# First attention: queries and keys of two heads projected in one matmul, the keys' second halves brought over by DMA

### Which function is being tuned?

```python
def _L0_attn_ref(X, Wq, Wk, Wv, Wpost):
    Q = (X @ Wq).reshape(n, s, NUM_HEADS, KEY_WIDTH)
    K = (X @ Wk).reshape(n, s, NUM_HEADS, KEY_WIDTH)
    V = (X @ Wv).reshape(n, s, NUM_HEADS, VALUE_WIDTH)
    inv_sqrt_d = 1.0 / math.sqrt(KEY_WIDTH)
    raw_attn = jnp.einsum('bshe,bthe->bsth', Q, K * inv_sqrt_d)
    attn = jax.nn.softmax(raw_attn, axis=2)
    A = jnp.einsum('bsth,bthe->bshe', attn, V).reshape(n, s, NUM_HEADS * VALUE_WIDTH)
    A = jax.nn.gelu(A, approximate=False)
    return X + A @ Wpost
```

### What was edited?

The weights hold each head once, two heads side by side, so that P is now one projection for the queries of both heads (P0) and one for their keys (P1): two steps in a pair in place of four, each matmul of the same size. Head 0 comes out in partitions 0 to 63, head 1 in 64 to 127. ScalarE and VectorE split each P in two instructions of 64 partitions; VectorE writes the low query parts across to the other half. The keys' parts lie in one half only, and four DMAs from SBUF to SBUF (64 partitions x 4 KB each) bring `kh` and `kl` of each head to the other half; the first score of each head waits for them. The list of the second half has P in its first two places, and the scores begin one place earlier.

```diff
+    s_dp = [sem(f"a0_keys_doubled_{h}") for h in range(2)]
-        wqk, wv, wo = sb("wqk", [P, 2, 2, P]), sb("wv", [P, P]), sb("wo", [P, PAIRS, P])
+        wqk, wv, wo = sb("wqk", [P, 2, P]), sb("wv", [P, P]), sb("wo", [P, PAIRS, P])
...
-            second += [("B", kt)] + ([("P", kt)] + weighed if kt < 4 else
-                                     [("S", 2 * kt - 8)] + weighed + [("S", 2 * kt - 7)])
+            scores = [("S", n) for n in (2 * kt - 7, 2 * kt - 6) if 0 <= n < NS]
+            second += [("B", kt)] + ([("P", kt)] if kt < 2 else scores[:1]) + weighed + scores[1:]
...
             @block.sync
+                def double_keys(J):
+
+                    for h in range(2):
+                        own, other = (slice(0, WIDE), slice(WIDE, P))[::1 - 2 * h]
+                        sp.wait_ge(s_hi, J * 4 + h + 3)
+                        sp.dma_start(kh[other, h, :].bitcast(F32), kh[own, h, :].bitcast(F32)).then_inc(s_dp[h], 16)
+                        sp.wait_ge(s_lo, J * 4 + h + 3)
+                        sp.dma_start(kl[other, h, :].bitcast(F32), kl[own, h, :].bitcast(F32)).then_inc(s_dp[h], 16)
+
+                double_keys(0)
...
                         sp.dma_start(wv[:], d["L0_v"][bass.ds(p + 1, 1)].rearrange("a p f -> p (a f)")).then_inc(s_wv, 16)
+                        double_keys(it + 1)
...
-                def project(J, k, offset):
-
-                    if k == 0:
+                def project(J, r, offset):
+                    if r == 0:
                         pe.wait_ge(s_wq, 16 * (J + 1))
-                    h, r = k // 2, k % 2
-                    if k < 2:
-                        pe.wait_ge(s_P, J * 2 * NS + 2)
-                    else:
-                        pe.wait_ge(s_lo, J * 4 + k - 1)
+                    pe.wait_ge(s_P, J * 2 * NS + 2)
                     for c in range(2):
-                        mm = pe.matmul(score_ps[r][:, c * CH:(c + 1) * CH], wqk[:, h, r, :],
+                        mm = pe.matmul(score_ps[r][:, c * CH:(c + 1) * CH], wqk[:, r, :],
                                        t.HT[:, bass.ds(offset + c * CH, CH)], start=True, stop=True)
                     mm.then_inc(s_pj, 1)
...
                     if c == 0 and n < 2:
-                        pe.wait_ge(s_lo, J * 4 + n + 3)
+                        pe.wait_ge(s_lo, J * 4 + 2 * n + 2)
+                    if c == 0 and i == 0:
+                        pe.wait_ge(s_dp[j], J * 32 + 32)
...
-                def split_high(J, k):
-                    h, r = k // 2, k % 2
-                    act.wait_ge(s_pj, J * 4 + k + 1)
-                    dst = (qs, kh)[r][:, h, :]
-                    act.activation(dst, score_ps[r], ACT.Copy, scale=scale if r == 0 else 1.0).then_inc(s_hi, 1)
+                def split_high(J, r):
+                    act.wait_ge(s_pj, J * 2 + r + 1)
+                    for h in range(2):
+                        own = slice(h * WIDE, (h + 1) * WIDE)
+                        act.activation((qs, kh)[r][own, h, :], score_ps[r][own], ACT.Copy,
+                                       scale=scale if r == 0 else 1.0).then_inc(s_hi, 1)
...
-                def split_low(J, k):
-                    h, r = k // 2, k % 2
-                    dve.wait_ge(s_hi, J * 4 + k + 1)
-                    if r == 0:
-                        rows = qs[WIDE:, h, :]
-                        dve.scalar_tensor_tensor(rows, score_ps[0][WIDE:], scale, rows.bitcast(F32), ALU.mult,
-                                                 ALU.subtract).then_inc(s_lo, 1)
-                    else:
-                        dve.tensor_tensor(kl[:, h, :], score_ps[1], kh[:, h, :].bitcast(F32),
-                                          ALU.subtract).then_inc(s_lo, 1)
+                def split_low(J, r):
+
+                    for h in range(2):
+                        own, other = (slice(0, WIDE), slice(WIDE, P))[::1 - 2 * h]
+                        dve.wait_ge(s_hi, J * 4 + 2 * r + h + 1)
+                        if r == 0:
+                            dve.scalar_tensor_tensor(qs[other, h, :], score_ps[0][own], scale, qs[own, h, :].bitcast(F32),
+                                                     ALU.mult, ALU.subtract).then_inc(s_lo, 1)
+                        else:
+                            dve.tensor_tensor(kl[own, h, :], score_ps[1][own], kh[own, h, :].bitcast(F32),
+                                              ALU.subtract).then_inc(s_lo, 1)
...
```

More of the change, by code:

```diff
@@ L2195, in _ @@
                         it = b * PAIRS + p
-                        sp.wait_ge(s_pj, it * 4 + 4)
-                        sp.dma_start(wqk[:].rearrange("p h r f -> p (h r f)"),
-                                     d["L0_qk"][bass.ds(p + 1, 1)].rearrange("a p h r f -> p (a h r f)")).then_inc(s_wq, 16)
+                        sp.wait_ge(s_pj, it * 2 + 2)
+                        sp.dma_start(wqk[:].rearrange("p r f -> p (r f)"),
+                                     d["L0_qk"][bass.ds(p + 1, 1)].rearrange("a p r f -> p (a r f)")).then_inc(s_wq, 16)
                         sp.wait_ge(s_vp, it * 2 + 3)
                         sp.dma_start(wv[:], d["L0_v"][bass.ds(p + 1, 1)].rearrange("a p f -> p (a f)")).then_inc(s_wv, 16)
+                        double_keys(it + 1)
+                for h in range(2):
+                    sp.wait_ge(s_dp[h], 32 * (BATCH * PAIRS + 1))
                 sp.wait_ge(s_wv, 16 * (BATCH * PAIRS + 1))
@@ L2269, in _ @@
                 pe.wait_ge(s_one, 1)
-                for k in range(4):
-                    project(0, k, 0)
+                for r in range(2):
+                    project(0, r, 0)
                 for n in range(NS):
@@ L2330, in _ @@
                 act.sem_inc(s_ea, 1)
-                for k in range(4):
-                    split_high(0, k)
+                for r in range(2):
+                    split_high(0, r)
                 for n in range(NS):
@@ L2404, in _ @@
                 dve.sem_inc(s_at, 1)
-                for k in range(4):
-                    split_low(0, k)
+                for r in range(2):
+                    split_low(0, r)
                 for n in range(NS):
@@ L2503, in heads @@
     def heads(name):
-        return a(name).reshape(P, 8, 2, 64).transpose(1, 0, 2, 3)
+        return a(name).reshape(P, 8, P).transpose(1, 0, 2)
     wrap = np.arange(9) % 8
-    qk = np.stack([heads("L0_attn_Wq"), heads("L0_attn_Wk")], 3)
-    out["L0_qk"] = c(np.concatenate([qk, qk], 4)[wrap])
+    out["L0_qk"] = c(np.stack([heads("L0_attn_Wq"), heads("L0_attn_Wk")], 2)[wrap])
     out["L0_v"] = c(a("L0_attn_Wv").reshape(P, 8, P).transpose(1, 0, 2)[wrap])
```

### What did one profiled run look like?

One profiled execution on the slowest core, in us unless ns is written; L12 is line 12 of the kernel. 1 busy time (PEld: TensorE's weight loads), 2 busy tenths in 40 slices (PEclk: granted clock), 3 DMA queues, 4 the chain that ended last, 5 costly groups with the idle time before them and its releaser, 6 DMA issues. The chain is left out here.

```text
span 5111.8 us, 67589 instructions
## 1 busy us (share of the span) xinstructions
PE 4230.1 (83%) x21763; PEld 2228.2 (44%) x21763; DVE 3134.4 (61%) x6680; ACT 2383.1 (47%) x4327; POOL 784.3 (15%) x795
## 2 busy tenths in 40 slices
PE   6999999999999998794788896975788875995146
PEld 4555555555555554442333333332333334442035
DVE  5666566656666665444777666754676767227943
ACT  4555555555555554342455563522566551442012
POOL 0000000000000000232111212311222110330222
PEclk9999999999999999797788897986888887997558
DMA  1000000000000000000011100001110100000022
GB/s 41 5 6 5 5 5 5 7 3 7 5 5 5 6 5 11 9 8 30 35 50 45 44 19 14 8 15 43 44 43 28 46 20 1 11 7 4 0 85 75
DMA packets 68975, 103.30 MB, mean 20 GB/s; under 512 B 12736, under 2 KB 52288, under 8 KB 63808
## 3 DMA queue, kind: packets, MB, share of 16 engines
q1 hardware_dynamic: 66752, 96.92, 5.7%
q0 software_dynamic: 2048, 4.20, 0.3%
HBM read 75.01 MB, written 27.00 MB: 20 GB/s over the span
## 5 line engine op out<-in xcount | busy, mean ns | idle before, releaser
L1987 ACT ACTIVATE a_p<-PS 128x512 f32<-128x512 f32 (+3 forms) x1536 | 670.8, 491 | 475.7 <-PE PS L1878 467.5
L2325 ACT ACTIVATE a_p<-PS,a_nmax 128x1024 f32<-128x1024 f32 x520 | 580.0, 1115 | 478.9 <-DVE a_nmax L2382 465.4
L2382 DVE TENSOR_REDUCE a_nmax<-PS 128x1 f32<-128x1024 f32 x520 | 636.9, 1225 | 252.8 <-PE PS L2239 250.1
L2062 DVE TENSOR_REDUCE a_nmax<-PS 128x2 f32<-128x1024 f32 (+3 forms) x640 | 571.9, 902 | 324.9 <-PE PS L1888 319.1
L2265 PEld LDWEIGHTS PS<-ident,a_p 128*128 128x128 f32 x4096 | 451.5, 141 | 312.4 <-issue 241.3
L2265 PE MATMUL PS<-ident,a_p 128*128 128x128 f32 x4096 | 550.6, 277 | 12.5 <-issue 11.8
L2252 PE MATMUL PS<-a_blk,a_vst 128*64 128x512 f32 x2048 | 545.3, 616 | 0.0
L1878 PE MATMUL PS<-a_qs,a_ks 64*128 64x512 f32 (+3 forms) x1536 | 437.9, 484 | 121.7 <-DMA a_qs<-a_nmaxt 80.7
L2422 DVE COPY a_blk<-PS 128x512 f32<-128x512 f32 x512 | 352.0, 687 | 188.6 <-PE PS L2265 186.6
L1888 PE MATMUL PS<-a_ks,a_qs 64*128 64x512 f32 (+3 forms) x1536 | 357.8, 415 | 110.9 <-DMA a_qs<-a_qs 86.8
L1915 PE MATMUL PS<-a_p,a_vst 128*32 128x256 f32 (+2 forms) x4608 | 417.8, 438 | 13.9 <-ACT a_at L1995 12.2
(11 more groups left out here) (356 smaller groups left out, 5756.3 us busy)
## 6 DMA issues: line engine op xcount, KB each, us to landing
a_qs<-a_split SPq DMA_DIRECT2D x128, 128.0 KB
a_ks<-a_split SPq DMA_DIRECT2D x64, 256.0 KB
a_wqk<-in_L_qk SPq DMA_DIRECT2D x33, 256.0 KB, 2.6
a_split<-a_high SPq DMA_DIRECT2D x16, 512.0 KB
a_split<-a_low SPq DMA_DIRECT2D x16, 512.0 KB
f_w<-in_L_w SPq DMA_DIRECT2D x32, 128.0 KB, 2.1
a_qs<-a_nmaxt SPq DMA_DIRECT2D x256, 4.0 KB
f_sel_f<-in_gate_rows SPq DMA_DIRECT2D x3, 1024.0 KB, 4.8
```

The costliest lines, as they stand in the source:

```text
L1987: act.activation(probs[:, x % RING, j, 0:WIDTH[s]], filled(("T", it, s, j))[:, 0:WIDTH[s]], ACT.Exp, scale=scale).then_inc(s_tf, 1)
L2062: last = dve.tensor_reduce(nm[:, it % 2, place, 2 * p:2 * p + 2, i % 4], ps[:, :, 0:rest], AX, ALU.max, negate=True)
L2325: act.activation(probs[c][:, j, i, :], score_ps[n % 2], ACT.Exp, bias=nmax[:, NS * c + n:NS * c + n + 1], accum_out=sums[:, c, n:n + 1]).t ...
L2382: dve.tensor_reduce(nmax[:, NS * c + n:NS * c + n + 1], score_ps[n % 2], AX, ALU.max, negate=True).then_inc(s_mx, 1)
```

### How fast was the old version?

| what | value |
|---|---|
| time, median of 3 (lowest to highest) | 5098.07 us (5085.99 to 5104.14) |
| the profiled execution: time, span | 5113.55 us, 5111.8 us |
| TensorE matmul busy | 4230.1 us (83% of the span) |
| VectorE busy | 3134.4 us (61%) |
| ScalarE busy | 2383.1 us (47%) |
| granted TensorE clock, mean | 0.88 |
| first attention's projections in the trace | 46.4 to 1989 us |

### What was predicted before the run?

The prediction took TensorE to bound the first attention: 3.76 us of projections saved less 2.4 us of new waits gives about 1.4 us a pair, 45 us in 32 pairs, so 5053 us, between 5025 and 5088 eight times in ten.

### Did it help?

The edit hardly moved the run time (-0.48%).

The changed kernel took 5076.89 us (median of 15 executions, 5067.11 to 5083.81) against 5102.79 us for the kernel before (15 executions): 25.9 us less, a ratio of 0.9952 with a 95% interval of 0.9944 to 0.9961. It is faster, by half a per cent. The time lies inside the predicted range, but the gain is only about half of the 45 us forecast.

A forecast was written before the change was run, and what follows sets the result against it.

The forecast's parts named there:

- TensorE bounds the stage: In the first attention TensorE sets the pace, 254.32 of 256 us busy at the full granted clock.
- VectorE's splits would hold up the third and the fourth transposition: Second half: query and key splits precede block copies TensorE needs, so the fourth transposition begins 2.0 us late.
- the first score of the next pair would wait some 0.4 us for the DMA of the keys: After the fourth transposition: 256 KB of low key parts land at 719.6; 0.4 us allowed for neighbours in the queue.
- the size of the gain per pair: Each pair of heads: 3.76 us saved less 2.4 us of new waits, about 1.4 us net.
- Its largest term: Two projections a pair go from TensorE, 1.88 us each, 3.76 us, or about 120 us in 32 pairs.
- The strongest case for a slower kernel: SBUF copies take 6 us, not 2.6; first score waits 5.1 us against 3.76 saved; about 5141 us; slower 0.06.

### Why was the prediction wrong in the size of the gain?

The change made the kernel faster, 5102.79 to 5076.89 us (ratio 0.9952, interval 0.9944 to 0.9961), because the first attention is bound by TensorE and two of its four projections a pair are gone. The main cause of the gain being small is that the moved work gave most of it back: per pair 3.44 us of TensorE's schedule came out, the pair became only 0.87 us shorter (58.30 to 57.43 us), and 2.57 us were lost again (2.89 in new waits, less 0.32 that the new order saves). The larger part, 2.01 us, is VectorE's: its four splits of projected queries and keys into high and low parts now stand in two neighbouring places of its list, ahead of the copies of two transposed blocks, and TensorE waits 0.81 and 1.20 us for these. With VectorE's list put in another order and the scores in their old places, and all copies made, these waits shrank to one of 0.62 us by the same gaps, and a pair took 55.47 us. The rest, 0.56 us, comes from the new places of the scores.

What was predicted, and what happened:

- That TensorE bounds the stage, and that VectorE's splits would hold up the third and the fourth transposition of a second half (B2 and B3) by 2.0 us together, was right: 2.01 us. With the copies of the keys left out these two waits stayed as they were (0.74 and 1.13 us of idle time in the trace), so they are not the DMA's. The Trainium skill, in the specifications at the head of "TensorE: Matmul & The Clock Gate", has the queue of VectorE as strictly first in, first out; the trace agrees: the copy of the second transposed block starts only at 710.95 us, after both query splits, though its transposition was done by 708.3.
- That the first score of the next pair would wait some 0.4 us for the DMA of the keys was right in size: 0.35 us by the gaps, and the pair became 0.39 us shorter without the copies. The 0.4 us were an allowance that came from no row, so the close fit is in good part luck. From the start of the issue, head 0's low key parts (256 KB, 64 partitions) took 3.2 us until the score began; the forecast had 2.6 us from the weights' load, and that allowance. The Trainium skill ("DMA: Bandwidth & Descriptors", anatomy of one DMA) fits 2.0 us plus the bytes at 436 GB/s for DMAs issued by GpSimd, an estimate of 2.6 us for these 256 KB; the measurement, of a DMA issued by SyncE with another in flight, is longer, and decides.
- The step that failed is the size of the gain per pair, 1.36 us forecast against 0.87. Its largest term was mis-sized: the two projections that went were counted at their duration, 1.88 us each, 3.76 together, though the transpositions and weighings were taken by the gaps between starts. In the trace the next step starts before the projection has ended: from the start of a projection to the start of the step behind it the kernel before took 1.72 us (709.55 to 711.27), so two are worth 3.44 us. The places that were emptied show the same: a transposition, a projection and the start of the weighing behind took 2.74 us (718.71 to 721.45), and without the projection 1.02 (711.70 to 712.72 in the changed kernel), 1.72 less. With the scores back in their old places TensorE's list is that of the kernel before without two projections, and that run bears it out: a pair became 58.30 less 56.87, 1.43 us shorter, and 3.44 less the two waits of 2.01 is 1.43. Over 32 pairs this mis-sizing is 10 us.
- The forecast looked at the front of the second half alone. At its end the last score had moved, so that two weighings of values stand next to each other, and the second waits 0.53 us for ScalarE's copy of its block. Against that, steps in the new list follow each other faster by 0.32 us: a score behind a transposition and a weighing behind a weighing take 0.85 and 0.88 us without a wait, where a weighing behind a transposition and a score behind a weighing took 1.02 and 1.01, which gives 0.30 of it. With the 0.35 us before the first score this makes 0.56 us where 0.4 was forecast, 5 us over 32 pairs; putting the scores back in their old places took out just these 0.56 us.
- The start of the stage was left out of the sum. There nothing hides the DMAs: the first score waits 6.35 us (2.56 with the copies left out), and the granted clock is 0.53 over the next 9 us. The loop's first pair begins 3.5 us later than before, 4 us later than with the copies left out. So 43.5 us (32 x 1.36), less 10, 5 and 3.5, leaves 25 us; 25.9 were measured, and in the two traces the stage's last output projection begins 24.3 us earlier (1987.30 us instead of 2011.57).
- The strongest case for a slower kernel, copies that take 6 us, did not come: 3.2 us. But the DMA was closer to being the limit than the sum showed. With VectorE's list alone reordered, so that the copies of these blocks stand ahead of half of the splits, the kernel took 5088.29 us, no gain, since the first score then waited 1.50 us for the DMA and the granted clock fell in some pairs; without the copies alone it took 5060.55 us; with both edits 5003.2 us. In the changed kernel the two limits of the first score end within 0.4 us of each other, and either edit alone frees little. With the copies kept, VectorE's list reordered and the scores in their old places it took 5003.54 us (ratio to the kernel before 0.9834, interval 0.9808 to 0.9859), with 55.47 us a pair: 2.83 us less than before, of the 3.44 that the two projections are worth.

The turns from the last pair of a batch to the first of the next vary by up to 5 us each between the runs, and most of that goes with the granted clock: it is 0.89 in the changed kernel during the output projection there, and the steps behind it take up to 31.3 us; with VectorE's list reordered and the copies left out it is 1.00, and they take 28.0 us. Between the kernel before, whose clock falls there too, and the changed one the turns differ by no more than the pairs do (240.1 us against 238.0 for the three). Open: what makes the clock fall at the turns in one run and not in another.

### What carries over to other kernels?

Count work taken from a pipelined engine by the gaps between starts in the timeline, not by durations. When a change pulls instructions of a side engine together, walk its list in order and see which waited-for copy now stands behind them; then look for the limit that ends second, because freeing the first alone may show nothing. Walk the whole period, its end and the start of the stage too, where nothing hides a transfer.

### What did the hardware show unexpectedly?

With VectorE's list reordered, TensorE waited 0.55 us and then 1.50 us, some 1.1 us of matmuls between them. In 9 of the loop's 32 pairs the granted clock was then 0.58 to 0.61 over the next 4.1 us, so mostly at the lower of its two levels (1.2 instead of 2.4 GHz), and those pairs took 1.5 us more; in the others, with the same waits, it stayed at 1.00. What sets the 9 apart no run shows. The Trainium skill ("TensorE: Matmul & The Clock Gate", what's actually happening) says that a monitor sets the clock by how busy TensorE has lately been; the falls after these waits, and after the 6.35 us at the start of the stage, agree.
